# Replacement values for NaN and infinities: a clamp and one combined minimum and maximum in place of two comparisons and a sum

### Which function is being tuned?

```python
def _L0_ffn_ref(h, gate_w, gate_b, w1, b1, w2, b2):      # h: 8192 tokens of 128 values
    ...                                     # top-1 routing to 8 experts, capacity 1.25 T / E
    hmid = jax.nn.relu(jnp.einsum('ecd,edf->ecf', buf, w1) + b1[:, None, :])
    ybuf = jnp.einsum('ecf,efd->ecd', hmid, w2) + b2[:, None, :]
    pos_g = jnp.minimum(pos, C - 1)
    y_tok = ybuf[idx, pos_g] * (prb * kept)[:, None]
    y = y_tok.reshape(B, L, D)
    y = jnp.nan_to_num(y, nan=0.0, posinf=10000.0, neginf=-10000.0)
    return y
x = x + _L0_gnn_ref(_layernorm(x, axis=-1), adj, adj, L0_gnn_W1, L0_gnn_W2, L0_gnn_W3)
x = x + _L0_ffn_ref(_layernorm(x, axis=-1), L0_ffn_gate_w, L0_ffn_gate_b, ...)
```

### What does the change do?

The comparison with the largest finite number, the one with its negative, and the sum of both are replaced by a clamp to -10000 and 10000, and an operation that takes the minimum of the value and 0 and then the maximum of that and the clamped value. For a NaN, an infinity or a negative infinity this second tensor is what the predicated copy writes; the copy's predicate, `y_bad`, is unchanged.

```diff
-        y_pos = sb("y_pos", [P, 4, D])
-        y_neg = sb("y_neg", [P, 4, D])
+        y_cut = sb("y_cut", [P, 4, D])
...
                 dve.wait_ge(y_set, n + 1)
-                v.tensor_scalar(y_pos[:, t, :], yy[:, t, :], F32_MAX, INF_TO, ALU.is_gt, ALU.mult)
-                v.tensor_scalar(y_neg[:, t, :], yy[:, t, :], -F32_MAX, -INF_TO, ALU.is_lt, ALU.mult
-                                ).then_inc(y_neg_set, 1)
-
+                v.tensor_scalar(y_cut[:, t, :], yy[:, t, :], -INF_TO, INF_TO, ALU.max, ALU.min).then_inc(y_cut_set, 1)
                 v.tensor_scalar(y_bad[:, t, :], yy[:, t, :], 0.0, 0.0, ALU.mult, ALU.add)
-                dve.wait_ge(y_neg_set, n + 1)
-                v.tensor_tensor(y_inf[:, t, :], y_pos[:, t, :], y_neg[:, t, :], ALU.add).then_inc(y_inf_set, 1)
+                dve.wait_ge(y_cut_set, n + 1)
+
+
+                v.scalar_tensor_tensor(y_inf[:, t, :], yy[:, t, :], 0.0, y_cut[:, t, :], ALU.min, ALU.max
+                                       ).then_inc(y_inf_set, 1)
                 dve.wait_ge(y_inf_set, n + 1)
                 v.tensor_copy(res_row[n % YR][:, t], r[:, t, ROW_TOKEN])
                 v.copy_predicated(yy[:, t, :], y_bad[:, t, :].bitcast(U32), y_inf[:, t, :]).then_inc(y_fixed, 1)
```

More of the change, by code:

```diff
@@ L34 @@
 LN_EPS = 1e-5
-F32_MAX = 3.4028234663852886e38
 INF_TO = 10000.0
@@ L217, in adj_gnn_moe_kernel @@
         y_done, y_read, y_set, res_set = sem("y_done"), [sem(f"y_read{i}") for i in range(2)], sem("y_set"), sem("res_set")
-        y_neg_set, y_inf_set, y_fixed = sem("y_neg_set"), sem("y_inf_set"), sem("y_fixed")
+        y_cut_set, y_inf_set, y_fixed = sem("y_cut_set"), sem("y_inf_set"), sem("y_fixed")
         block = ctx.enter_context(nc.Block())
```

### What does the profiler show before the change?

The page is one execution under the profiler, slowest core; times in us unless marked ns, Lnnn a source line. Parts: engine busy times, 40 slices in busy tenths (PEclk is TensorE's granted clock), DMA queues, the critical chain, the costliest instruction groups (busy, mean ns, idle before and its releaser), DMA issues. The chain is left out here.

```text
span 429.5 us, 7416 instructions
## 1 busy us (share of the span) xinstructions
PE 395.8 (92%) x2596; PEld 353.0 (82%) x2596; DVE 321.8 (75%) x1096; ACT 216.8 (50%) x424; POOL 211.4 (49%) x199
## 2 busy tenths in 40 slices
PE   6999999999999999999999979899999999999900
PEld 6988888888888887888888858798999898999900
DVE  5488897797788788788887664576987877878750
ACT  3444554544545455444454524365757566575710
POOL 2111434543553553452343140437788488886775
PEclk9899999999999999999999996899999999999975
DMA  7951153323423413312210132104222122320001
GB/s 221 348 196 30 57 180 110 106 87 106 132 66 100 146 52 103 94 44 80 61 51 20 53 105 58 36 3 130 70 77 52 37 72 46 90 65 29 8 14 37
DMA packets 50196, 36.23 MB, mean 84 GB/s; under 512 B 4644, under 2 KB 44554, under 8 KB 50160
## 3 DMA queue, kind: packets, MB, share of 16 engines
q1 hardware_dynamic: 39216, 25.98, 20.5%
q0 software_dynamic: 4608, 6.64, 4.9%
q10 hardware_dynamic: 6336, 3.15, 2.5%
HBM read 19.52 MB, written 19.17 MB: 90 GB/s over the span
## 5 line engine op out<-in xcount | busy, mean ns | idle before, releaser
L420 POOL DMA_INDIRECT out<-y,res_row x80 | 100.2, 1252 | 33.4 <-issue 26.7
L373 POOL DMA_INDIRECT slots<-row,slot_no x64 | 65.4, 1022 | 94.7 <-DVE slot_no L727 50.1
L512 ACT ACTIVATE hid<-bank,b_t 128x512 f32<-128x512 f32 (+1 forms) x100 | 57.5, 606 | 44.2 <-PE bank L895 43.5
L1070 PE MATMUL bank<-w_sb,hid 128*128 128x128 f32 x640 | 75.3, 275 | 0.0
L1070 PEld LDWEIGHTS bank<-w_sb,hid 128*128 128x128 f32 x640 | 73.3, 192 | 0.0
L469 ACT ACTIVATE h_h<-bank 128x512 fp32r<-128x512 f32 x64 | 38.3, 598 | 57.9 <-PE bank L895 57.9
L346 POOL TENSOR_TENSOR rstd<-ve,minus_half 128x4 f32<-128x4 f32 x16 | 16.6, 1036 | 79.7 <-DVE ve L607 79.7
L891 PE MATMUL bank<-ah_h,gw_h 128*128 128x512 f32 x128 | 53.1, 415 | 0.3 <-DVE h_l L638 0.3
L895 PE MATMUL bank<-ah_l,gw_h 128*128 128x512 f32 x128 | 51.6, 403 | 0.0
L892 PE MATMUL bank<-ah_h,gw_l 128*128 128x512 f32 x128 | 50.2, 392 | 0.0
L638 DVE SCALAR_TENSOR_TENSOR h_l<-bank,h_h 128x512 fp32r<-128x512 f32 x64 | 43.5, 683 | 1.8 <-ACT h_h L469 1.4
(11 more groups left out here) (121 smaller groups left out, 862.4 us busy)
## 6 DMA issues: line engine op xcount, KB each, us to landing
slots<-no_row SPq DMA_DIRECT2D x4, 1320.0 KB, 8.1
row<-in_x SPq DMA_DIRECT2D x16, 256.0 KB, 3.1
out<-row SPq DMA_DIRECT2D x16, 256.0 KB, 3.4
taken<-slots SPq DMA_DIRECT2D x15, 264.0 KB, 3.0
xin<-in_x ACTq DMA_DIRECT2D x12, 256.0 KB, 2.8
w_in<-in_L_ffn_w SPq DMA_DIRECT2D x8, 256.0 KB, 4.1
w_sb<-in_L_ffn_w SPq DMA_DIRECT2D x8, 256.0 KB, 4.5
taken<-slots SPq DMA_DIRECT2D x10, 132.0 KB, 3.1
```

Source lines behind the costliest of these rows:

```text
L373: nc.gpsimd.indirect_dma_start(out=slots, out_offset=bass.IndirectOffsetOnAxis(slot_no[g % 2][:, j:j + 1], 0), in_=row[g % 2][:, j, :], in ...
L420: nc.gpsimd.indirect_dma_start(out=out_rows, out_offset=bass.IndirectOffsetOnAxis(res_row[n % YR][:, t:t + 1], 0), in_=y[n % YR][:, t, :], ...
L512: nc.scalar.activation(hid[:, k, cols], ps_h[k][:, cols], ACT.Relu, bias=b1_t[:, e * FC + k:e * FC + k + 1]).then_inc(hid_set, 1)
L1070: op = mm(ps_y[n % 2][:, t * P:(t + 1) * P], hid[:, k, t * P:(t + 1) * P], w2_sb[:, e, k, :], start=k == 0 and t == 0, stop=k == FC - 1 an ...
```

### What were the times without the change?

| what | value |
|---|---|
| median of three runs | 428.79 us (428.56 to 429.76) |
| the profiled execution | 431.26 us, span 429.5 us |
| TensorE matmul (PE) busy | 395.8 us (92%) |
| VectorE (DVE) busy | 321.8 us (75%) |
| ScalarE (ACT) busy | 216.8 us (50%) |
| GpSimd (POOL) busy | 211.4 us (49%) |

### What was predicted before the run?

The prediction took GpSimd's issue of scattered stores to set the end, with TensorE full where the change acts. Its sum was 428.79 - 0.4 = 428.4 us; it predicted 428.3 us, range 425.8 to 429.5.

### What happened to the run time?

New time over old: 0.987, so faster.

The changed kernel took 422.48 us against 428.68 us (medians of four runs each; ratio 0.987, 95% interval 0.982 to 0.992). The ratios and intervals leave out the few runs over 1.5% above the fastest of their kernel, so they are not exactly the quotients of the medians. Runs of either kernel spread over 6 to 8 us, so the pair was timed once more, with ten runs against thirteen: 423.56 against 425.51 us, ratio 0.996 (0.991 to 1.000). Over all 14 runs of the changed kernel and all 45 of the kernel before, made in three series, the medians are 423.3 and 427.1 us. So the change is a gain of 2 to 6 us, by the draw of the runs; the second interval just reaches 1.000.

What follows compares the result with a forecast made beforehand.

Steps and rivals of the forecast that it cites:

- the end is set by GpSimd's calls and not by TensorE: At the kernel's end, GpSimd's scattered stores lag: VectorE's last result at 415.12 us, last store issued 424.73 to 425.70 us.
- the operation taken out costs about 0.34 us: In each block's finish, one 512-wide clamp-like operation of 0.43 us goes; as it overlaps its neighbour, about 0.34 us is saved.
- the combined operation costs what the sum did: In finish, the addition of two tensors (0.69 us) becomes a combined operation also reading two tensors, counted as equal.
- a call is held once in each block, until the predicated copy is over: Once a block, a GpSimd store call takes 2.35 us instead of 0.97, held until VectorE's predicated copy ends.
- The window from the addition to the copy keeps its length, so the hold stays and only its phase moves: In VectorE's finish, the hold on GpSimd's calls remains; GpSimd and the end should come 0.34 us earlier.
- 0.4 us: Gain at the kernel's end: GpSimd 0.34 us earlier, perhaps 0.1 more from the last blocks.
- a shrinking backlog and an end 2 to 4 us earlier: If the combined operation held GpSimd less than the addition, backlog could shrink by up to 1.38 us in some blocks.
- every gain over 0.3% together: Whole kernel faster by over 0.3%: chance 0.35, against 0.55 for within 0.3% and 0.10 for slower.
- two-input operations do the holding: In finish, VectorE's two-input operations cover the last part of the 2.35 us store call, the copy ending at 355.92 us.

### Why was the prediction wrong?

The main cause of the measured gain is that VectorE's replacement of NaN and infinities holds up GpSimd's store calls, that GpSimd's calls set the end of the kernel, and that with one 0.34 us operation less per block a call is held in every second block instead of in each, so that GpSimd catches up with VectorE between its two drains. The kernel took 422.48 us instead of 428.68 us (423.56 instead of 425.51 us when timed again). The 80 store calls took 92.2 us instead of 100.2 us in the first two traces, and 6 of them instead of 10 took over 2 us. At the fourth block from the end, whose result VectorE had ready 115.0 us after its first one in both kernels (the results are the ends of the `finish` of each block), GpSimd was 6.9 us late before (call at 410.43 us for a result of 403.54 us) and 0.8 us late after (401.20 us for 400.41 us). From there it issues 12 calls back to back: 15.3 us before, 16.0 us after. From the first result to the first of these calls it was 121.9 us before and 115.8 us after. So the whole difference, -6.1 + 0.7 = -5.4 us, is that of the time from the first result to the end of the last call, 137.2 against 131.8 us. Two further traces of the old kernel have 137.4 and 134.1 us, one of the changed kernel 131.6 us.

Two experiments show that it is the time taken off VectorE, and not the combined operation in the sum's place: with one comparison taken out of the old kernel and the old sum kept, it took 423.95 us (ratio 0.993, 0.989 to 0.997), and with a third one-input operation put back into the changed kernel it took 427.47 us (1.000, 0.996 to 1.004). One run with its trace shows that the replacement work is what delays GpSimd: with all of it left out no call was over 1.47 us, and the kernel took 417.23 us.

Step by step:

- That the end is set by GpSimd's calls and not by TensorE: right. TensorE was as full after (20.00 of 20 us), and the last call still ended 6 us behind the last result.
- That the operation taken out costs about 0.34 us and that the combined operation costs what the sum did: right, 657 against 659 ns.
- That a call is held once in each block, until the predicated copy is over: right for most blocks of the trace that it was read from.
- "The window from the addition to the copy keeps its length, so the hold stays and only its phase moves": this is the step that failed. The hold is a meeting of two rhythms and not a cost of each block: with VectorE 0.34 us shorter per block, a call was held in every second block only. An undisturbed call is over 0.97 us after its start. In the old kernel the call at 360.34 us would have ended at 361.31 us, 0.17 us after the sum began, and was held for 1.36 us; in the changed one the call at 357.00 us would have ended at 357.97 us, 0.05 us after the combined operation began, and lost 0.15 us. These two differ by about a tenth of a microsecond, less than the 0.34 us by which the forecast moved the window, and it did not ask whether the call would still meet it. It passed the 0.34 us on to the end once and so came to 0.4 us, where it was 2 to 6 us.
- The case that would have been right, a shrinking backlog and an end 2 to 4 us earlier, was named, but with the wrong condition (a combined operation that holds less), and every gain over 0.3% together had a chance of 0.35.
- That two-input operations do the holding: wrong in part. With the sum replaced by two one-input operations of the same time, calls were held for 1.4 us all the same, up to 0.13 us behind the last of five one-input operations, and the kernel became slower, 430.92 us (1.012, 1.007 to 1.018), for a reason that its trace, of a 426.89 us run, does not show. The page "SBUF — State Buffer" of the Trainium skill says, under "Who interferes with whom", that `copy`, `cast` and `tensor_scalar` can run in a two-port mode in which they and GpSimd block each other, the first to issue having the ports for its whole instruction, and that a two-input operation contends only with a GpSimd instruction that reads. The first half agrees with this run, but which calls pass is not explained: in the old kernel one that began 0.12 us ahead of three one-input operations lost 0.03 us only. By the second half alone a call that has only its descriptors left to write would not be held by the sum and the predicated copy; in the old kernel the held calls ended with that copy (355.88 against 355.92 us), so either they still had something to read or that does not hold here. What part of a call is held was not measured.
- The range began at 425.8 us; the times of the old kernel that were known then, three within 1.2 us beside a traced run of 431.26 us, made its runs look steadier than they are. The kernel before itself ran from 423.13 to 431.42 us in 45 runs. Some of that comes ahead of the changed code (the first `finish` began between 282.9 and 285.3 us in its three traces), some from GpSimd's phase: the last call ended 10.6, 10.6 and 6.8 us behind the last result.

What stays open: why GpSimd takes up behind its first drain in one phase or another, and what exactly decides whether a call is held. Making the window 0.16 us longer in the changed kernel brought the hold back in the blocks ahead of that drain, but not behind it, and the time stayed at 423.3 us (0.995, 0.990 to 0.999). And the place of a call's undisturbed end is no rule even for single calls. In the old kernel's first trace calls that would have ended 0.44 us after the sum began (at 394.40 and 405.97 us) lost 0.15 us only, and of two that would have ended just before it one lost 0.03 us (400.13 us) and one 1.70 us (306.09 us). That small shifts decide is therefore read off the traces, and not shown by an experiment that sets the margin. Open as well is what the old kernel does when it takes less than 425 us, as in 13 of 45 runs: its three traces are of runs of 426.55 us and more.

### What carries over to other kernels?

Where GpSimd issues DMAs while VectorE works on the same core, look at the spread of the call's duration (here 0.97 to 2.67 us) and at what VectorE does under the long ones; VectorE time that looks free beside a full TensorE may be paid for in GpSimd's calls. If both engines run in step, a change of a few tenths of a microsecond can free a call or have it held in every block, so such a change must be timed, and a forecast of it should give both outcomes a fair chance. Compare stages from a common event in both traces, and time a kernel in ten or more runs, before a difference of 1% is put down to the change.

### What was not expected of the hardware?

- A run of back-to-back one-input operations on 128x512 fp32 tensors held a store call for 1.4 us and freed it 0.13 us after the last one; in the kernel before, the small cast of 128x4 between the sum and the predicated copy (0.17 us) did not free a held call either.
- The two drains of GpSimd cost 4.8 to 5.4 us and 3.3 to 3.5 us of idle time in all ten traces. Behind the first one two traces of the old kernel part: both had come to it 1.2 us behind VectorE's result, and went on 6.4 and 3.7 us behind.
- After 3 us of idle TensorE the clock stood at 1.2 GHz for lengths that differed between traces (0.50 and 0.86 against 0.66 and 1.00 in the stretches 260 to 265 and 265 to 270 us), in stretches that no change had touched.
